# Causal attention and expert routing: values and additions first in each step, masks one step later, statistics by tile, two normalisings moved from VectorE to ScalarE, images begun one ahead

### Which function is being tuned?

```python
x = x + conv_attention(group_norm(x))            # 8 heads, keys and values from a stride-2 depthwise convolution
t = tokens(x)                                    # (16, 1024, 128)
e = layer_norm(t)
Q, K, V = e @ WQ.T, e @ WK.T, e @ WV.T
W = Q @ K.T / sqrt(128)
M = where(W == 0, 0, tril)                       # causal, and 0 where a score is exactly 0
A = exp(W - max(W, -1)) * M                      # the maximum goes over all 1024 keys
t = t + (A / (sum(A) + 1e-9)) @ V
flat = layer_norm(t)
gates = top-2 of softmax(flat @ router_w.T) over 8 experts, renormalised
t = t + sum over the two experts of gate * (silu(flat @ w1.T) * (flat @ w3.T)) @ w2.T
```

### What was edited?

In each iteration VectorE now adds tile i-3 first, masks tile i-1 next, and takes the maximum of tile i after that; TensorE forms the values of tile i-3 first. GpSimd's diagonal mask follows one iteration later. The statistics for the routing are taken tile by tile, right after the maximum, in place of one batch. VectorE no longer normalises: it forms -mean x rstd, and ScalarE applies scale and bias, in two halves of four tiles (16 activations an image in all, and one tiny activation ahead of each set). ScalarE waits for the older scatters ahead of the routing half. The choices, targets and gates are spread over more iterations, the preparations get other iterations, and the scatters of an image start at iteration 5 in place of 3 and end at iteration 3 of the next period in place of 0. Turned input tiles and their statistics are for image b+2 in place of b+1, so that the convolution stage prepares two images ("x" and "y") where it prepared one.

```diff
-        HEAD = ("x0", "x1", "e0", "e1", "g0", "g1")
-        HEAD_AT = {(NB - 1, 1): "x0", (NB - 1, 2): "x1", (NB - 1, 6): "e0", (NB - 1, 7): "e1",
+        HEAD = ("x0", "x1", "y0", "y1", "e0", "e1", "g0", "g1")
+        HEAD_AT = {(NB - 1, 1): "x0", (NB - 1, 2): "x1", (NB - 1, 3): "y0", (NB - 1, 4): "y1", (NB - 1, 6): "e0", (NB - 1, 7): "e1",
                    (NB, 0): "g0", (NB, 1): "g1"}
-        HEAD_STATS_AT, HEAD_NORM_AT = (NB - 1, 3), (NB - 1, 4)
+        HEAD_STATS_AT = {(NB - 1, 3): 0, (NB - 1, 6): 1}
+        HEAD_NORM_AT = {(NB - 1, 4): 0, (NB, 1): 1}
...
-    prepared = {0: (("x0", 1), ("x1", 1)), 1: (("c", -2),), 2: (("v0", 0), ("v1", 0)), 3: (("e0", 1), ("e1", 1)),
-                4: (("g0", 1), ("g1", 1)), 5: (), 6: (("r0", -1), ("r1", -1)), 7: (("l", -1),)}
+    prepared = {0: (), 1: (("v0", 0), ("v1", 0)), 2: (("e0", 1), ("e1", 1)), 3: (("c", -2),),
+                4: (("g0", 1), ("g1", 1)), 5: (("x0", 2), ("x1", 2)), 6: (("r0", -1), ("r1", -1)), 7: (("l", -1),)}
...
-CHOICES_AT, STATS_AT, NORM_AT, TARGETS_AT, ROUTE_STATS_AT, ROUTE_NORM_AT = 0, 1, 2, 3, 4, 5
-SCATTERS_AT = {3: (0, 1), 4: (2, 3), 5: (4, 5, 6), 6: (7, 8, 9), 7: (10, 11, 12)}
-LATE_SCATTERS_AT = {0: (13, 14, 15)}
+FIRST_CHOICE_AT, SECOND_CHOICE_AT, GATE_EXPS_AT, TARGETS_AT, GATES_AT = 0, 1, 2, 4, 5
+STATS_AT, MEANS_AT, SHIFT_AT = 6, 7, 0
+ROUTE_MEANS_AT, ROUTE_SHIFT_AT = 3, 4
+READY = 2
+SCATTERS_AT = {5: (0, 1, 2), 6: (3, 4, 5), 7: (6,)}
+LATE_SCATTERS_AT = {0: (7, 8), 1: (9, 10, 11), 2: (12, 13, 14), 3: (15,)}
...
                 def period(b, slot):
                     for i in range(TT):
-                        if has(b):
-                            pool.wait_ge(masked, b * TT + i + 1)
-                            block_ = probs[:, i % 2, i * P:(i + 1) * P]
+                        image, _, j = tile(b, slot, i - 1)
+                        if has(image):
+                            pool.wait_ge(masked, image * TT + j + 1)
+                            block_ = probs[:, j % 2, j * P:(j + 1) * P]
                             pool.tensor_tensor(block_, block_, tril[:], ALU.mult).then_inc(diag_done, 1)
-                        if i == STATS_AT and has(b + 1):
-                            pool.wait_ge(ve_ready, b + 1)
+                        if i in LATE_SCATTERS_AT and has(b - 3):
+                            scatters(1 - slot, LATE_SCATTERS_AT[i])
+                        if i == MEANS_AT and has(b + 2):
+                            pool.wait_ge(ve_ready, 2 * (b + 2 - READY) + 1)
                             pool.tensor_tensor(ln_rs[:], ln_ve[:], minus_half[:], ALU.pow).then_inc(rs_ready, 1)
-                        if i == ROUTE_STATS_AT and has(b - 1):
-                            pool.wait_ge(rt_ve_ready, b)
+                        if i == ROUTE_MEANS_AT and has(b - 1):
+                            pool.wait_ge(rt_ve_ready, 2 * (b - 1) + 1)
                             pool.tensor_tensor(rt_rs[:], rt_ve[:], minus_half[:], ALU.pow).then_inc(rt_rs_ready, 1)
...
-                        if i in LATE_SCATTERS_AT and has(b - 3):
-                            scatters(1 - slot, LATE_SCATTERS_AT[i])
...
-                def token_stats(b):
-
-                    wait_evacuated(dve, b - 1, "x1")
+                def token_stats(n):
+
+                    wait_evacuated(dve, n - 2, "x1")
                     for t in range(TT):
-                        dve.bn_stats(ln_st[:, t, :], XT[:, b, t, :])
+                        dve.bn_stats(ln_st[:, t, :], XT[:, n, t, :])
+
+                def token_means(n):
                     dve.drain()
                     for t in range(TT):
                         last = dve.bn_aggr(ln_mv[:, t, :], ln_st[:, t, :])
                     last.then_inc(mv_ready, 1)
-                    dve.wait_ge(mv_ready, b)
+                    dve.wait_ge(mv_ready, n - READY + 1)
                     dve.tensor_scalar(ln_ve[:], ln_mv[:, :, 1], LN_EPS, None, ALU.add).then_inc(ve_ready, 1)
 
-                def token_norm(b):
-                    dve.wait_ge(rs_ready, b)
-                    if not (isinstance(b, int) and b == 1):
-                        dve.wait_ge(work_full[BANK["e1"]], use_no(b - 2, "e1") + 1)
-                    for t in range(TT):
-                        last = dve.tensor_scalar(e_tok[:, t, :], XT[:, b, t, :], ln_mv[:, t, 0:1],
-                                                 ln_rs[:, t:t + 1], ALU.subtract, ALU.mult)
-                    last.then_inc(e_ready, 1)
+                def token_shift(n):
+                    dve.wait_ge(rs_ready, n - READY + 1)
+                    dve.scalar_tensor_tensor(out=ln_shift[:], in0=ln_mv[:, :, 0], scalar=-1.0, in1=ln_rs[:],
+                                             op0=ALU.mult, op1=ALU.mult).then_inc(ve_ready, 1)
 
                 def tile_max(b, i):
                     dve.wait_ge(s_full, b * TT + i + 1)
...
 
-                def route_stats(r):
-                    dve.drain()
-                    for t in range(TT):
-                        dve.bn_stats(rt_st[:, t, :], XT[:, r, t, :])
+                def tile_stats(r, t):
+
+                    dve.bn_stats(rt_st[:, t, :], XT[:, r, t, :])
+
+                def route_means(r):
                     dve.drain()
                     for t in range(TT):
                         last = dve.bn_aggr(rt_mv[:, t, :], rt_st[:, t, :])
                     then("mv", r, last)
                     dve.tensor_scalar(rt_ve[:], rt_mv[:, :, 1], LN_EPS, None, ALU.add).then_inc(rt_ve_ready, 1)
 
-                def route_norm(r, slot):
+                def route_shift(r):
                     dve.wait_ge(rt_rs_ready, r + 1)
-                    if not (isinstance(r, int) and r < 2):
-
-                        dve.wait_ge(scattered[slot], 8 * DUMMIES + PER_IMAGE // 2 * (r - slot))
-                    for t in range(TT):
-                        dve.tensor_scalar(rows[:, slot, t, 0:P], XT[:, r, t, :], rt_mv[:, t, 0:1],
-                                          rt_rs[:, t:t + 1], ALU.subtract, ALU.mult)
-                    dve.tensor_copy(rows[:, slot, :, TOKEN].bitcast(I32), token_i[:, r, :]).then_inc(rows_ready, 1)
+                    dve.scalar_tensor_tensor(out=rt_shift[:], in0=rt_mv[:, :, 0], scalar=-1.0, in1=rt_rs[:],
+                                             op0=ALU.mult, op1=ALU.mult).then_inc(rt_ve_ready, 1)
 
                 def per_tile(a):
...
+                def first_choice(r):
 
                     wait_evacuated(dve, r + 1, "l")
                     choose_one(r, 0, logits)
+
+                def second_choice(r):
                     then("rest", r, dve.scalar_tensor_tensor(
                         out=rest[:], in0=pick[:, 0, :, :], scalar=-BIG, in1=logits[:], op0=ALU.mult, op1=ALU.add))
...
+                    dve.tensor_copy(rows[:, slot, :, TOKEN].bitcast(I32), token_i[:, r, :])
...
                 def period(b, slot):
                     for i in range(TT):
-                        if has(b):
-                            tile_max(b, i)
-                        if i == CHOICES_AT and has(b - 2):
-                            choices(b - 2)
-                        if at(b, i) == (0, 4):
-                            number()
-                        if i == STATS_AT and has(b + 1):
-                            token_stats(b + 1)
-                        if i == NORM_AT and has(b + 1):
-                            token_norm(b + 1)
-                        if i == ROUTE_STATS_AT and has(b - 1):
-                            route_stats(b - 1)
-                        if i == ROUTE_NORM_AT and has(b - 1):
-                            route_norm(b - 1, 1 - slot)
-                        if i == TARGETS_AT and has(b - 2):
-                            targets(b - 2, slot)
-                            gates(b - 2, slot)
                         summed = tile(b, slot, i - 3)
                         if has(summed[0]):
                             add(*summed)
+                        image, _, j = tile(b, slot, i - 1)
+                        if has(image):
+                            mask(image, j)
+                        image, _, j = tile(b, slot, i - 4)
+                        if has(image):
+                            dve.wait_ge(added, image * TT + j + 1)
                         if has(b):
-                            mask(b, i)
+                            tile_max(b, i)
+                        if has(image):
+                            tile_stats(image, j)
+                        if i == ROUTE_MEANS_AT and has(b - 1):
+                            route_means(b - 1)
+                        if i == ROUTE_SHIFT_AT and has(b - 1):
+                            route_shift(b - 1)
+                        if i == SHIFT_AT and has(b + 1) and not at(b + 1, i) == (READY - 1, i):
+                            token_shift(b + 1)
+                        if i == FIRST_CHOICE_AT and has(b - 2):
+                            first_choice(b - 2)
```

(98 more changed lines are left out.)

### Where does the old version spend its time?

How to read it: one execution, slowest core, us unless ns; L and a number is a source line. 1 busy time by engine, 2 the same in 40 slices (tenths; PEclk the granted TensorE clock), 3 DMA queues, 4 the chain that set the end, 5 groups by cost and what they waited for, 6 DMA issues and landing times. The chain is left out here.

```text
span 2067.0 us, 45504 instructions
## 1 busy us (share of the span) xinstructions
PE 1862.9 (90%) x11956; PEld 1396.3 (68%) x11956; DVE 1356.7 (66%) x3732; ACT 985.3 (48%) x2210; POOL 1349.0 (65%) x1623
## 2 busy tenths in 40 slices
PE   3999999999999988988889898984399999999997
PEld 2665666656666546655666566653399999999997
DVE  3777777777777757888778777875444444444443
ACT  0555555555555544444344343431255555555554
POOL 1767677677676635455554555556488888788887
PEclk8999999999999999999999999997699999999999
DMA  6333333232333221111111111111244454444544
GB/s 208 90 75 78 74 77 78 74 77 72 76 78 76 53 78 56 32 45 37 40 38 42 38 40 37 45 35 51 63 64 65 63 66 64 62 66 63 64 65 51
DMA packets 175444, 132.08 MB, mean 64 GB/s; under 512 B 33437, under 2 KB 164933, under 8 KB 175301
## 3 DMA queue, kind: packets, MB, share of 16 engines
q0 software_dynamic: 55808, 52.50, 15.9%
q1 hardware_dynamic: 118341, 77.16, 14.2%
q10 hardware_dynamic: 1152, 0.54, 0.1%
HBM read 31.47 MB, written 46.71 MB: 38 GB/s over the span
## 5 line engine op out<-in xcount | busy, mean ns | idle before, releaser
L1773 POOL DMA_INDIRECT out<-f_y,f_rows x272 | 423.8, 1558 | 45.7 <-POOL f_waited L1771 41.9
L496 DVE TENSOR_REDUCE neg_max<-s_bank 128x2 f32<-128x512 f32 x512 | 328.3, 682 | 65.9 <-PE s_bank L788 63.4
L1836 DVE SCALAR_TENSOR_TENSOR f_hidden<-f_silu,f_rows,f_h_bank 128x341 f32<-128x341 f32 x272 | 155.4, 571 | 305.5 <-ACT f_silu L1805 282.8
L623 ACT ACTIVATE probsT<-st_bank 128x512 f32<-128x512 f32 x512 | 277.3, 597 | 71.5 <-PE st_bank L806 71.3
L1205 POOL DMA_INDIRECT routed<-a_rows,a_target_idx x256 | 252.3, 985 | 68.8 <-issue 68.8
L1582 PE MATMUL a_score_bank<-t_eT,t_gT 128*128 128x512 f32 x512 | 254.2, 621 | 1.2 <-DVE a_val L1249 1.2
L379 POOL TENSOR_TENSOR odd_sums<-probsT 128x512 f32<-128x512 f32 x128 | 162.1, 1275 | 129.3 <-ACT probsT L623 78.7
L1884 PE MATMUL f_y_bank<-w,f_hiddenT 114*128 (+1 forms) x1632 | 230.3, 277 | 1.3 <-ACT f_hiddenT L1797 1.3
L1215 POOL TENSOR_TENSOR a_causal_probs<-a_causal_probs,a_tril 128x128 f32<-128x128 f32 x128 | 58.3, 456 | 248.0 <-DVE a_causal_probs L1301 240.7
L1884 PEld LDWEIGHTS f_y_bank<-w,f_hiddenT 114*128 114x128 f32 (+1 forms) x1632 | 203.1, 191 | 8.3 <-issue 1.8
L1797 ACT ACTIVATE f_hiddenT<-f_hT_bank 114x384 f32<-114x384 f32 x272 | 133.6, 491 | 142.2 <-PE f_hT_bank L1875 80.7
(11 more groups left out here) (224 smaller groups left out, 3752.6 us busy)
## 6 DMA issues: line engine op xcount, KB each, us to landing
q_stack<-q_high SPq DMA_DIRECT2D x512, 64.0 KB, 2.1
f_rows<-routed SPq DMA_DIRECT2D x272, 66.0 KB
q_stack<-q_low POOLq DMA_DIRECT2D x256, 64.0 KB, 2.3
out<-X SPq DMA_DIRECT2D x16, 512.0 KB, 3.2
X<-in_x SPq DMA_DIRECT2D x1, 6144.0 KB, 21.3
out<-f_y,f_rows POOLq DMA_INDIRECT x272
q_stack<-max_rows SPq DMA_DIRECT2D x256, 4.0 KB
routed<-a_rows,a_target_idx POOLq DMA_INDIRECT x256
```

Source lines behind the costliest of these rows:

```text
L496: dve.tensor_reduce(neg_max[:, i % 2, CT * j:CT * (j + 1)], s_bank[h % 2][:], AX_X, ALU.max, negate=True).then_inc(max_ready, 1)
L623: act.activation(probsT[:, i % 4, c, lt, :], st_bank[lt][:], ACT.Exp).then_inc(exp_done, 1)
L1773: pool.indirect_dma_start(out=out, out_offset=bass.IndirectOffsetOnAxis(ap=rows[:, i, TOKEN:TOKEN + 1].bitcast(I32), axis=0), in_=y[:, i, ...
```

### How long did it take before?

| what | number |
|---|---|
| time, median of 3 runs | 2069.62 us (2067.84 to 2073.09) |
| the profiled execution: time, and its span | 2068.77 us, 2067.0 us |
| busy over the span: PE, DVE, ACT, POOL | 1862.9, 1356.7, 985.3, 1349.0 us |
| L1582 scores, PE, 512 matmuls | 254.2 us |
| L1607 values, PE, 1152 matmuls | 159.3 us, 44.0 us idle before them |
| L1294 row maximum, DVE, 128 | 155.8 us, 1217 ns each |
| L1478 exponential, ACT, 128 | 94.6 us, 739 ns each |
| L1205 scatters of rows, POOL, 256 | 252.3 us, 985 ns each |

### Did it help?

The kernel now needs 3.8% less time.

The kernel takes 1992.04 us (median of 4 runs, 1987.65 to 1992.88) where it took 2070.32 us (median of 4): a ratio of 0.9617, with a 95% interval of 0.9598 to 0.9636, 78.3 us less. On the chip of the first experiments the same two kernels give 0.9554, so ratios are compared within a chip.

What follows compares the result with a forecast made beforehand. TensorE and VectorE in turn set the attention stage, neither full; closing TensorE's two waits gives 69 us for 16 images, less 12 for remaining or new waits: 2069.6 less 57 is 2012 us, between 1985 and 2045.

Steps and rivals of the forecast that it cites:

- no engine was full: Attention stage, per 200 us: TensorE busy 174.9, VectorE 157.9, ScalarE 80.4, so none is full.
- TensorE's waits on VectorE: Attention stage: 20.4 of TensorE's 25.1 idle us in 200, for the addition (12.6) and normalised rows (7.8).
- values and additions first: Attention iterations: this order keeps a long VectorE batch from holding TensorE's next tile; no separate size given.
- the mask's wait for its exponential: VectorE's order in attention: the mask waits for its own tile's exponential; listed as a cause without a size.
- The relief of VectorE: Attention stage: 80 normalising operations, 22.5 us in 200, leave VectorE, 4.7 us an image.
- ScalarE's share: Sixteen small activations an image, at most 0.29 us each, some 4.7 us, against 25 us an image idle.
- The two waits: TensorE's waits for addition and normalised rows: 20.4 us in 200, 4.3 us an image, 69 us for 16.
- TensorE's work as fixed in time: Attention stage: TensorE's work stays the same, so the sum gives it no gain.
- the rival: ScalarE waits for older scatters ahead of an exponential: 5 us an image, 70 us, 2140 us; slower by over 0.3%: 0.08.
- The later scatters: GpSimd's scatters only move later and may cost a few us after the last image.

Runs made afterwards that it cites:

- the first experiments: First six runs: single edits to the changed kernel or the kernel before, and the change unedited (0.9554); kernel before took 2086.4 to 2087.5 us.

### Why the forecast of faster was right, and its reason only in part

**The main cause.** The gain comes from a schedule in which TensorE finds its inputs ready, and each of three parts is needed for the whole of it: normalisings on ScalarE, masks one iteration later, and an iteration of lead between a normalised tile and its transpose. The whole change gave a ratio of 0.9554 to the kernel before, on a chip on which that took 2087 us. There, putting the normalisings back on VectorE gave 0.9726 and putting the masks back 0.9794; taking the lead away gave 0.981, on another chip of the same speed (2086 us). The three losses of 0.017, 0.024 and 0.026 add up to more than the gain of 0.045, so the parts depend on each other. The first two put on the kernel before, one at a time, gave 1.0029 and 1.005, and both together 1.0071: each cut TensorE's wait for the addition, and each time another wait filled the place. In the stage of attention TensorE idled 76.6 of 652.0 us before and 30.3 of 573.3 us after.

The three parts are not all of it. Both the run with normalisings and masks moved on the old schedule (1.0071) and the changed kernel without the lead (0.981) lack the lead and have the other two parts. The 0.026 between them lies in the rest of the change, though some 0.006 may be the chips, as the whole change gave 0.9617 on one and 0.9554 on another. Of that rest, the spreading of VectorE's batches is worth 0.006 and the place of values and additions nothing that can be measured.

**What bounded the kernel.** The forecast said that no engine was full in the stage and that TensorE's waits on VectorE were the loss, the addition first and the normalised rows second. That was right: over the stage they were 35.5 and 19.5 us of 76.6, and only 0.4 us of them is left.

**What removes them: this step failed.** The forecast said that values and additions first, so that a batch no longer holds the next tile, free TensorE. With values and additions last again and all else as changed the kernel took 1992.85 us, ratio 0.9536 beside 0.9554 for the change: in that schedule their place is worth nothing. The forecast did list the mask's wait for its exponential among the causes, but gave the later mask no part in the remedy, and had no word on the lead. A wait that names the addition only says that VectorE came late with it. What made it late was what stood ahead on VectorE (a mask behind its own exponential, 16 normalisings an image, batches), and once that is gone the addition is in time wherever it stands: put last, it held TensorE 3.6 us in the stage, where it held it 35.5 before. Batches alone cost 0.6%: with VectorE's statistics, choices, places and gates in batches again the ratio was 0.9677, where the change gives 0.9617.

**The relief of VectorE.** It was counted as 4.7 us an image, and that was right in kind: VectorE is busy 454.5 us in the stage where it was 512.7, 3.6 us less for each of 16 images. Alone it was worth nothing, which the forecast did not see: with only the normalisings moved the ratio was 1.0029. On the old schedule the tiles then came from ScalarE in the iteration in which TensorE turned them, and TensorE waited 24.1 us in 200 for them.

**ScalarE's share was mis-sized.** The forecast took at most 0.29 us for one normalising activation from a 128x144 copy. They last 486 and 495 ns, and four in a row take 1.65 us, 0.41 us each: 6.6 us an image in place of 4.7. ScalarE had the room (124.7 us busy of 200). The Trainium skill, "ScalarE: Activation LUTs", Rules for kernel authors, budgets about 0.3 us for an activation with a bias of one value per partition, and 0.83 ns per element; an estimate from that page is 0.3 + 128 x 0.00083 = 0.41 us. These activations have a scale per partition as well; the trace agrees in a run of four (1.65 us), while a single record is longer (0.49 us).

**The size.** The forecast was 2012 us, 57 us less; measured are 78.3 us less, and the range held it. In part that was luck, as two terms were off in opposite directions. The two waits were scaled from 200 us to 69 us, of which 57 were to be won; over the whole stage they were 55.0, and 46.3 us of idle time went. The sum also took TensorE's work as fixed in time, and this was the term that was short: 32.4 us of TensorE's busy time went too, for the same matmuls. Part of these is the clock. In the kernel before, a wait of 2.15 us for an addition was followed by 3.7 us at a granted clock of 0.54, with four score matmuls at 2.79 us in place of 1.88; over the stage the mean went from 0.96 to 0.99. An estimate, busy time scaled by the mean clock, is 575.4 x (1 - 0.96 / 0.99) = 17 us. With the lead taken away from the change the mean clock was 0.96 again and TensorE was busy 556.8 us, which is 13.8 more than with the whole change (543.0) and 18.6 less than before (575.4) at the same mean clock. So about half of the 32.4 us is not the clock. That half may be ends of matmuls ahead of waits, which the profile models; no run shows it. The Trainium skill, "TensorE: Matmul & The Clock Gate", HAM oscillation, tells of a kernel in which a wait for a DMA ahead of each tile leaves the next tile on the lower clock each time. The trace agrees in kind, for waits on another engine and not at each tile: 0.54 behind the 2.15 us wait, and 1.00 from 1000 to 1200 us after the change.

**The end of the stage and the rival.** The later scatters were to cost perhaps a few us after the last image; that stretch became shorter, from 77.7 to 72.7 us. The strongest way to the slower side was ScalarE standing for older scatters ahead of an exponential. From 749 to 1395 us of the kernel after no wait of ScalarE for scatters shows.

**What stays open.** The lead alone, put on the kernel before, was not run. That the new places of scatters, transposes and choices are needed beside the lead is likely and not shown by a run. With masks later and normalisings on ScalarE on the old schedule, TensorE waited 13.5 us in 200 for GpSimd's diagonal part; in the trace of that run the part stood behind two scatters on GpSimd, and the change has put the scatters elsewhere. These places were not taken apart.

### What carries over to other kernels?

In a pipeline of engines with fixed orders, give each result one iteration between the engine that makes it and the one that takes it, and look for all hand-overs that lack it: here mending one or two of several only moved the wait, and with any one of three undone 0.017 to 0.026 of the gain of 0.045 went. A wait's name tells which result came last, not which instruction made its engine late; an experiment that moves only the named instruction tells the two apart. Short waits of TensorE cost twice here, as idle time (46.3 us) and as a lower clock behind some of them (an estimate of 14 to 17 us), so the gain of closing them is counted from both.

### What did the runs show of the hardware that was not expected?

A wait of TensorE as short as 2.15 us was followed by a granted clock of 0.54; from 1094.9 to 1098.4 us of the kernel before TensorE was busy 1.35 of 3.50 us. Not every such wait did this: after one of 2.15 us for an addition, which ended at 1013.44 us, four score matmuls took 1.88 us. A 128x128 activation with scale and bias per partition takes 0.41 us in a run of four on ScalarE, while VectorE did the same work in 0.27 to 0.30 us each in runs of eight; single records are 0.49 to 0.50 and 0.34 to 0.37 us.
